# Seven unused products on TensorE at the end of the first layer's recurrence

## The chip, the cores and the metric

The kernel runs on all eight NeuronCores of one Trainium2 chip. Every core runs the same program on its own batch row (256 tokens of width 128, all in float32) with its own copy of the weights; the cores exchange nothing. A core has TensorE (PE: matrix products into PSUM, eight banks of 512 columns), VectorE (DVE), ScalarE (ACT), GpSimd (POOL), and SyncE (SP), which here only issues DMAs. The metric is the device time of the slowest core in microseconds; smaller is better.

## The reference, cut to what matters

Two layers, each an attention and a feed-forward block, each block wrapped as `x = x + layernorm(block(layernorm(x)))`:

```python
x = x + _layernorm(_L0_attn_ref(_layernorm(x), ...))   # gated delta rule, 16 heads
x = x + _layernorm(_L0_ffn_ref(_layernorm(x), ...))    # 64 small networks of 16 units each
x = x + _layernorm(_L1_attn_ref(_layernorm(x), ...))   # causal attention with distance bias
x = x + _layernorm(_L1_ffn_ref(_layernorm(x), ...))    # 8 experts, the best 2 of each token

# the end of _L0_attn_ref, and _L0_ffn_ref
h_ = o * silu(z)
h_ = h_ * rsqrt(mean(h_ * h_) + EPS) * norm_weight
out = h_.reshape(b, s, VAL_DIM) @ W_out.T

s = einsum('btd,dm->btm', x, Win) + bin_
h = relu(s[..., None] * W1 + b1)
g = einsum('btmh,mh->btm', h, W2) + b2
out = einsum('btm,md->btd', g, Wout) + bout
```

The place of the change is between the last lines of the first attention (gating, norm of the heads, product with `W_out`) and the first lines of the feed-forward block behind it.

## The kernel before, in words

Each engine has one program, written out by hand in order, and executes it strictly in that order. Engines meet only by semaphores. The eight PSUM banks are handed out by the class `Banks`: `begin(name)` takes the next bank in turn (or the one named) and makes TensorE wait until its last reader is through; `filled` tells readers that a product is there, `used` that it has been read.

The first attention works in four spans of 64 tokens (C = 0 to 3). After the recurrence, for each span: VectorE gates the output (L1436, L1438), ScalarE squares it (L1111), VectorE sums the squares (L1442), ScalarE makes the root (L1115, L1117), VectorE scales the heads (`scale_heads`, L1446, which raises `h_ready`), TensorE turns the 128 x 512 tile with four transposes (`transposed`, L341) into a bank `hT{C}`, and ScalarE copies it out (`keep_turned`, L1121).

Then the tokens are two groups g of 128. `tail_out(g)` (L610) multiplies the turned heads with `W_out` in eight accumulated products into `delta{g}`. VectorE and ScalarE normalise it and add it to `x_res` (L112, L114, L118, L120, L1457), and take the moments of the next norm; `norm_output` (L125) writes the normalised `xn` and raises `f_normed`. `ffn_norm(g)` turns it on TensorE (bank `fT{g}`), ScalarE copies it out (`keep_norm`, L974), `ffn_hidden(g)` (L631) makes eight products of 128 x 128 x 128, ScalarE applies the relu with a scale and a shift to each (L1159), and `ffn_out(g)` (L639, L643) sums a bias product and eight more. Group 0 is one step ahead of group 1, and the work of one fills waits of the other.

TensorE's order here is: `ffn_bias` (L616), spans 0 and 1 turned, `tail_out(0)`, spans 2 and 3 turned (`tail_turn(1)`), `ffn_norm(0)`, `ffn_hidden(0)`, `tail_out(1)`, `ffn_out(0)`, `ffn_norm(1)`, `ffn_hidden(1)`, and then the second attention. The banks in this stretch are taken by turn, so the place of a `begin` in the program decides which bank it gets. A product in float32 stands in the trace as two records of TensorE, a transpose as one.

Of the kernel before, what the change touches and what calls it, by code (L numbers as in the profile page):

```python
# [12 lines left out]
PART = 128  # L13
# [118 lines left out]
def sandwich(nc, ins, out):  # L132
    with ExitStack() as ctx:
        def sb(name, shape):
            return ctx.enter_context(nc.sbuf_tensor(name, shape, F32))

        def sem(name):
            return ctx.enter_context(nc.semaphore(name))

        def part_of(whole, at, *shape):  # L140
# [11 lines left out]
        banks = Banks(nc, ctx)  # L152


        ident, ones, eps = sb("ident", [PART, PART]), sb("ones", [1, PART]), sb("eps", [PART, 2])
# [7 lines left out]
        wout, win_rep = sb("wout", [PART, VT, WIDTH]), sb("win_rep", [PART, MIDS * INNER])  # L163
# [42 lines left out]
        V, Z = (sb(n, [PART, SPANS, 512]) for n in ("V", "Z"))  # L206
# [8 lines left out]
        fxn = axn = mxn = [xn[:, g, :] for g in range(2)]  # L215
# [38 lines left out]
        state, state_kept, gated, squared, summed, rooted, h_ready = (  # L254
            sem(n) for n in ("state", "state_kept", "gated", "squared", "summed", "rooted", "h_ready"))
# [68 lines left out]
        with nc.Block() as block:  # L324
            @block.tensor
            def _(pe):
# [3 lines left out]
                def begin(name, **how):  # L330

                    ps = banks.take(name, **how)
                    for sem_of, value in banks.free_at(name):
                        pe.wait_ge(sem_of, value)
                    return ps

                def transposed(name, src, n=1):

                    ps = begin(name)
                    for i in range(n):  # L340
                        last = nc.tensor.transpose(ps[:, i * PART:(i + 1) * PART], src[:, i * PART:(i + 1) * PART], ident[:])  # L341
                    last.then_inc(banks.filled(name), 1)
# [253 lines left out]
                outputs_in(2)  # L596
                outputs_in(3)

                def tail_turn(g):
                    for C in (2 * g, 2 * g + 1):  # L600
                        pe.wait_ge(h_ready, C + 1)
                        transposed(f"hT{C}", Z[:, C, :], 4)

                def tail_out(g):
                    ps = begin(f"delta{g}")
                    pe.wait_ge(scaled, 2)
                    for C in (2 * g, 2 * g + 1):
                        pe.wait_ge(*banks.used_at(f"hT{C}"))
                    for n in range(VT):
                        last = nc.tensor.matmul(ps[:, 0:WIDTH], HT[:, n, g * PART:(g + 1) * PART], wout[:, n ^ 1, :],  # L610
                                                start=(n == 0), stop=(n == VT - 1))
                    last.then_inc(banks.filled(f"delta{g}"), 1)
# [2 lines left out]
                pe.wait_ge(in_ffn, 16 * 6)  # L615
                nc.tensor.matmul(ps[0:1, 0:WIDTH], b2_col[:], wout_raw[:], start=True, stop=True  # L616
                                 ).then_inc(banks.filled("ffn_bias"), 1)
                tail_turn(0)
                tail_out(0)

                def ffn_norm(g):
                    pe.wait_ge(f_normed, g + 1)
                    transposed(f"fT{g}", fxn[g])

                def ffn_hidden(g):
                    pe.wait_ge(*banks.used_at(f"fT{g}"))
# [126 lines left out]
                def moe_shift(g):  # L753
# [2 lines left out]
                    nc.tensor.matmul(ps[:, 0:WIDTH], gatesT[g][:], be_rows[:], start=True, stop=True  # L756
                                     ).then_inc(banks.filled(f"be{g}"), 1)

                tail_turn(1)
                ffn_norm(0)  # L760
                ffn_hidden(0)
                tail_out(1)
                ffn_out(0)
                ffn_norm(1)
                ffn_hidden(1)
                attn_norm(0)
# [985 lines left out]
```

## Time and profile before

| | |
|---|---|
| time, median of 3 runs | 169.19 us (169.1 to 169.31) |
| time of the profiled execution | 169.17 us |
| span of its slowest core (core 6) | 167.4 us |
| spans of the eight cores | 166.0 to 167.4 us |
| TensorE busy with products, core 6 | 130.0 us (78%), 1714 records |
| VectorE, ScalarE, GpSimd busy | 98.7, 88.2, 45.5 us |
| mean granted TensorE clock, core 6 | 0.905 |

The span runs from the first to the last instruction of a core; the time holds 1.8 us more than the longest span. Busy times of different engines lie beside each other. The granted clock is the share of TensorE's full rate of 2.4 GHz that the chip lets it have: in this trace it has two levels, 1.00 (2.4 GHz) and 0.50 (1.2 GHz). Values between come from stretches that hold both.

### The profile page before, as it was taken

Reading aid. Unit: us, or ns where it says so; the run is one execution under the profiler, and the core shown is the slowest. Engines: PE = TensorE matmul, PEld = TensorE weight load, DVE = VectorE, ACT = ScalarE, POOL = GpSimd, SP = SyncE. Lnnn points to the kernel's source line nnn. Section 1 sums busy time; section 2 is a strip of 40 time slices with the busy share of each in tenths; the row PEclk is TensorE's granted clock in tenths of the full one; section 3 lists DMA queues with packets and bytes.
Section 4 is the critical chain, followed back from the end, with each engine's and each line's share of the span. In section 5 each row is a group of like instructions: output and inputs, shape, how many; then the busy total and the mean of one; then the engine's idle time right before and its main releaser. Section 6 shows DMA issues by size and latency. Waiting matters only on the chain.

```text
span 167.4 us, 4316 instructions; the slowest of 8 cores (166.0 to 167.4 us)
## 1 busy us (share of the span) xinstructions
PE 130.0 (78%) x1714; PEld 96.7 (58%) x1714; DVE 98.7 (59%) x293; ACT 88.2 (53%) x267; POOL 45.5 (27%) x43
## 2 busy tenths in 40 slices
PE   0680687999919999999637968997999978997930
PEld 0460641533505689888516967866987768974400
DVE  4378698999999422457951151377345454614883
ACT  4255369996303685134752549179625968522111
POOL 7100649999940993700000000000000001000020
PEclk9999558999995699999995699999999999999695
DMA  4999999803600000000000000000000000000000
GB/s 97 220 297 277 312 293 302 250 21 143 237 0 4 4 4 4 4 0 4 0 0 4 0 0 2 4 2 0 0 4 0 0 4 2 0 0 0 0 21 17
DMA packets 5416, 10.60 MB, mean 63 GB/s; under 512 B 1098, under 2 KB 3732, under 8 KB 5268
## 3 DMA queue, kind: packets, MB, share of 16 engines
q1 hardware_dynamic: 5396, 10.32, 20.5%
q8 instruction: 14, 0.23, 0.6%
q14 instruction: 6, 0.05, 0.1%
HBM read 10.19 MB, written 0.13 MB: 62 GB/s over the span
## 4 chain that ended last, share of the span: by engine, by line
PE 38%; DVE 15%; POOL 12%; ACT 11%; issue 6%; DVEq 0%; POOLq 0%
PE psum L516 7%; PE psum L708 6%; POOL M_tiles L895 5%; POOL yk_yq L904 4%; PE psum L660 4%; ACT yk_yq L1179 3%; PE psum L726 2%; PE psum L643 2%; PE psum L535 2%; PE psum L631 2%; DVE mixed L1602 2%; PE psum L500 2%; DVE yk_yq L1540 2%; PE psum L684 2%; PE psum L610 2%
## 5 line engine op out<-in xcount | busy, mean ns | idle before, releaser
L956 POOL TENSOR_SCALAR x_res<-x_res,shift 128x128 f32<-128x128 f32 x1 | 0.6, 609 | 68.4 <-DVE xn L125 68.4
L427 PE MATMUL psum<-M_tiles,xnT_pad 128*64 128x512 f32 x64 | 17.1, 652 | 1.2 <-POOL M_tiles L895 1.2
L1179 ACT ACTIVATE yk_yq<-yk_yq,least 128x128 f32<-128x128 f32 (+1 forms) x32 | 14.2, 445 | 4.6 <-DVEq L1546 4.5
L1540 DVE CUSTOM_DVE_ANT_0 yk_yq<-psum,BK 128x128 f32<-128x128 f32 (+1 forms) x32 | 10.2, 355 | 5.0 <-PE psum L684 2.7
L1373 DVE TENSOR_TENSOR psum<-psum,D 128x31 f32<-128x31 f32 (+15 forms) x31 | 10.8, 349 | 1.1
L708 PE MATMUL psum<-D,T_tiles 128*128 128x64 f32 x96 | 11.2, 274 | 0.0
L1369 DVE TENSOR_TENSOR D<-D,psum 128x31 f32<-128x31 f32 (+15 forms) x31 | 10.5, 338 | 1.1
L708 PEld LDWEIGHTS psum<-D,T_tiles 128*128 128x128 f32 x96 | 11.0, 192 | 0.0
L895 POOL TENSOR_TENSOR M_tiles<-M_tiles,wqkv 128x1024 f32<-128x1024 f32 x4 | 9.3, 2363 | 0.3 <-POOLq L889 0.3
L516 PE MATMUL psum<-V,D 64*64 64x64 f32 x256 | 9.1, 220 | 0.0
L660 PE MATMUL psum<-xnT_pad,wqkv 128*128 128x128 f32 x64 | 8.2, 280 | 1.2 <-ACT xnT_pad L974 1.2
L427 PEld LDWEIGHTS psum<-M_tiles,xnT_pad 128*64 128x64 f32 x64 | 4.2, 145 | 8.3 <-issue 7.0
L516 PEld LDWEIGHTS psum<-V,D 64*64 64x64 f32 x256 | 8.2, 135 | 1.4 <-issue 1.3
L974 ACT ACTIVATE M_tiles<-psum 128x512 f32<-128x512 f32 x7 | 4.0, 592 | 9.4 <-PE psum L535 5.7
L695 PE MATMUL psum<-ident,yk_yq 128*128 128x128 f32 x48 | 7.0, 276 | 2.0 <-ACT yk_yq L1179 2.0
L393 PE MATMUL psum<-yk_yq 64*32 64x64 f32 x128 | 3.9, 311 | 5.9 <-ACT yk_yq L1013 5.9
L660 PEld LDWEIGHTS psum<-xnT_pad,wqkv 128*128 128x128 f32 x64 | 7.5, 192 | 1.7 <-ACT xnT_pad L974 1.5
L684 PE MATMUL psum<-D 64*128 64x128 f32 x96 | 7.0, 285 | 1.0 <-DVE D L1521 1.0
L1188 ACT ACTIVATE T_tiles<-psum 128x256 f32<-128x256 f32 (+1 forms) x16 | 7.2, 477 | 0.5 <-PE psum L695 0.5
L684 PEld LDWEIGHTS psum<-D 64*128 64x128 f32 x96 | 5.8, 187 | 2.7 <-DVE D L1521 1.3
L1521 DVE COPY D<-psum 128x512 f32<-128x512 f32 x6 | 4.1, 690 | 5.6 <-PE psum L660 5.3
L695 PEld LDWEIGHTS psum<-ident,yk_yq 128*128 128x128 f32 x48 | 5.4, 143 | 3.3 <-issue 3.2
(228 smaller groups left out, 315.8 us busy)
## 6 DMA issues: line engine op xcount, KB each, us to landing
M_tiles<-in_v_taps SPq DMA_DIRECT2D x1, 2048.0 KB, 17.2
BK<-in_distance_rows SPq DMA_DIRECT2D x1, 2048.0 KB, 18.4
wqkv<-in_wv SPq DMA_DIRECT2D x1, 512.0 KB, 11.7
wz<-in_wz SPq DMA_DIRECT2D x1, 512.0 KB, 18.2
win_rep<-in_win_rep SPq DMA_DIRECT2D x1, 512.0 KB
w_out<-in_wout_rep SPq DMA_DIRECT2D x1, 512.0 KB
wout<-in_wout SPq DMA_DIRECT2D x1, 512.0 KB, 18.4
BK<-in_wp SPq DMA_DIRECT2D x1, 512.0 KB, 17.8
```

The source lines that it names most:

```text
L427: last = nc.tensor.matmul(banks.tile(f"v{C}")[side(s), :], xnT_pad[:, C * SP + tap:(C + 1) * SP + tap], by_half(wv_taps[:, tap, :], s), st ...
L516: last = nc.tensor.matmul(ps(s)[:, own(n, r)], weights(s, n, r), right[side(s), own(n, r)], start=first and (n, r) == OWN_ORDER[0], stop=l ...
L660: last = nc.tensor.matmul(ps[:, j * PART:(j + 1) * PART], w[:, c:c + PART], axT[g][:], start=True, stop=True)
L684: last = nc.tensor.matmul(banks.tile(f"s{g}{i}")[:, c:c + PART], qT[g][at, tile, :], kT[b][at, tile, :], start=True, stop=True)
L695: last = nc.tensor.transpose(ps[:, e * TOKENS + b * PART:e * TOKENS + (b + 1) * PART], probs[j % AHEAD][:, e, c], ident[:])
L708: last = nc.tensor.matmul(ps[:, head(n)], PT[:, m, b * PART:(b + 1) * PART], AV[b][:].rearrange("p j n -> p (j n)")[:, head(m)], start=(b ...
L895: nc.gpsimd.tensor_tensor(wv_taps[:, tap, :], wv_taps[:, tap, :], wqkv[:, 2 * KEYS:], ALU.mult).then_inc(v_scaled, 1)
L1179: last = nc.scalar.activation(piece, piece, ACT.Exp, scale=-1.0, bias=least[j % AHEAD][:, e:e + 1], accum_out=sums[g][:, pair(j).start + 2 ...
L1188: nc.scalar.activation(PT[:, pair(j), cols], banks.tile(f"P{g}{j}")[:] .rearrange("p (e n) -> p e n", e=2)[:, :, cols], ACT.Copy).then_inc ...
L1369: nc.vector.tensor_tensor(part, B_ch[:, r, r + 1:CH].unsqueeze(1).to_broadcast(size), T_ch[:, 0:r + 1, r].unsqueeze(2).to_broadcast(size), ...
L1373: nc.vector.tensor_tensor(below, below, part, ALU.subtract).then_inc(T_steps, 1)
L1540: last = nc.vector.tensor_tensor_reduce(probs[j % AHEAD][:, e, 0:cols], banks.tile(name)[:, e * TOKENS:e * TOKENS + cols], bias[:, pair(j) ...
```

## The change

TensorE gets seven products of 128 x 128 x 256 between `tail_out(0)` and `ffn_norm(0)`: the identity as weights and the first 256 columns of `win_rep` as the moving operand. Three stand ahead of the turn of span 2, two between spans 2 and 3, two behind span 3. They go into the bank of `fT0`, which is for that reason taken earlier in the program (so that `fT0`, `hT2` and `hT3` get banks 4, 5 and 6, where `hT2`, `hT3` and `fT0` had these three). Nobody reads them; the transpose of `ffn_norm(0)` writes over the first 128 columns of the bank and is the first thing there to raise `filled`. No semaphore is added.

```diff
-                def tail_turn(g):
-                    for C in (2 * g, 2 * g + 1):
-                        pe.wait_ge(h_ready, C + 1)
-                        transposed(f"hT{C}", Z[:, C, :], 4)
+                def turn_heads(C):
+                    pe.wait_ge(h_ready, C + 1)
+                    transposed(f"hT{C}", Z[:, C, :], 4)
...
-                tail_turn(0)
+                turn_heads(0)
+                turn_heads(1)
                 tail_out(0)
+                idle = begin("fT0")
+
+                def keep_running(n):
+                    for _ in range(n):
+                        nc.tensor.matmul(idle[:, 0:256], ident[:], win_rep[:, 0:256], start=True, stop=True)
 
                 def ffn_norm(g):
                     pe.wait_ge(f_normed, g + 1)
-                    transposed(f"fT{g}", fxn[g])
+                    if g == 0:
+                        nc.tensor.transpose(idle[:, 0:PART], fxn[0], ident[:]).then_inc(banks.filled("fT0"), 1)
+                    else:
+                        transposed("fT1", fxn[1])
...
-                tail_turn(1)
+                keep_running(3)
+                turn_heads(2)
+                keep_running(2)
+                turn_heads(3)
+                keep_running(2)
                 ffn_norm(0)
                 ffn_hidden(0)
                 tail_out(1)
```

## Rows read from the trace of the kernel before

**Rows 1.** The page, clock line of the span in 40 slices.
```profile
PEclk9999558999995699999995699999999999999695
```
**Rows 2.** Spans and mean granted clock by core.
```profile
core 0: 166.1 us, clock 0.922
core 1: 167.2 us, clock 0.925
...
core 6: 167.4 us, clock 0.905
```
**Rows 3.** Stretches, core 6: engines' busy us (records), granted clock, DMA share, GB/s.
```profile
87.00:88.00 1.00, 0.00 (x0) 0.00 (x0) 0.00 (x0) 0.96 (x3) 0.00 (x0) 0.98 0.00 0
88.00:89.00 1.00, 0.47 (x1) 0.18 (x1) 0.59 (x3) 0.03 (x1) 0.00 (x0) 0.50 0.00 0
...
94.00:95.00 1.00, 1.00 (x8) 1.00 (x7) 0.00 (x0) 0.76 (x3) 0.00 (x0) 0.61 0.00 0
...
98.00:102.00 4.00, 2.73 (x20) 2.15 (x18) 2.15 (x10) 2.45 (x10) 0.00 (x0) 1.00 0.01 2
```
**Rows 4.** Chain of waits, core 6: start us, us, engine and line.
```profile
89.37 3.78 PE psum L631 x16
93.15 2.62 PE psum L610 x16
```
**Rows 5.** Timeline of TensorE, core 6: start, us, line; idle before and its releaser.
```profile
80.90 2.02 PE L610 MATMUL psum<-wout,HT 128*128 128x128 f32 x16 [0.83 <-ACT HT L1121]
84.52 0.66 PE L341 MATMUL psum<-ident,Z 128*128 128x128 f32 x4 [1.60 <-DVE Z L1446]
86.32 0.66 PE L341 MATMUL psum<-ident,Z 128*128 128x128 f32 x4 [1.14 <-DVE Z L1446]
88.53 0.47 PE L341 MATMUL psum<-ident,xn 128*128 128x128 f32 x1 [1.56 <-DVE xn L125]
89.37 3.78 PE L631 MATMUL psum<-xnT_pad,win_rep 128*128 128x128 f32 x16 [0.37 <-ACT xnT_pad L974]
92.94 2.83 PE L610 MATMUL psum<-wout,HT 128*128 128x128 f32 x16
95.70 0.48 PE L639 MATMUL psum<-out_bias,ones 1*128 1x128 f32 x2
96.12 2.05 PE L643 MATMUL psum<-w_out,T_tiles 128*128 128x128 f32 x16
```
**Rows 6.** The same view of core 6, after the low stretch.
```profile
99.07 0.34 PE L341 MATMUL psum<-ident,xn 128*128 128x128 f32 x1 [0.90 <-DVE xn L125]
99.77 2.05 PE L631 MATMUL psum<-xnT_pad,win_rep 128*128 128x128 f32 x16 [0.37 <-ACT xnT_pad L974]
...
108.41 2.05 PE L660 MATMUL psum<-xnT_pad,wqkv 128*128 128x128 f32 x16
110.30 1.88 PE L667 MATMUL psum<-wz,xnT_pad 128*128 128x512 f32 x4
```
**Rows 7.** The same view of core 1.
```profile
89.40 3.78 PE L631 MATMUL psum<-xnT_pad,win_rep 128*128 128x128 f32 x16 [0.37 <-ACT xnT_pad L974]
...
95.46 0.48 PE L639 MATMUL psum<-out_bias,ones 1*128 1x128 f32 x2
```
**Rows 8.** The same view of core 0.
```profile
85.49 1.12 PE L341 MATMUL psum<-ident,Z 128*128 128x128 f32 x4 [1.15 <-DVE Z L1446]
...
94.30 0.48 PE L639 MATMUL psum<-out_bias,ones 1*128 1x128 f32 x2
```
**Rows 9.** The same view of core 6, products of 256 columns early in the kernel.
```profile
6.31 3.53 PE L349 MATMUL psum<-xnT_pad,wqkv 128*128 128x256 f32 x8 [0.47 <-ACT xnT_pad L974]
...
10.14 2.00 PE L349 MATMUL psum<-xnT_pad,wqkv 128*128 128x256 f32 x8
```
**Rows 10.** Timeline of ScalarE, core 6: relu of the first half.
```profile
91.54 1.51 ACT L1159 ACTIVATE T_tiles<-psum,ffn_shift,ffn_cols 128x128 f32<-128x128 f32 x4 [2.22 <-PE psum L631]
```
**Rows 11.** Timeline of TensorE, core 6: the last pair of expert products.
```profile
156.19 3.66 PE L744 MATMUL psum<-BK,xnT_pad 128*128 128x512 f32 x4
```

## The prediction, made before the change was run

> **What bounds the kernel now.** I read the page's clock line first [rows 1]: besides the start there are dips in the middle, and one stands at slices 22 to 23, some 88 to 95 us. The spans come next [rows 2]: core 6 is slowest at 167.4 us with the lowest mean clock, 0.905; core 1 has 167.2, cores 3 and 4 lie beside core 1, and core 0 belongs to a faster set at 166.1. The stretches of core 6 [rows 3] place the dip: 0.98 in the microsecond from 87, 0.50 from 88, 0.61 in the one from 94. So the clock falls at 87.96 (0.98 = 1.00 less 0.04 at half) and returns at 94.78 (0.61 = 0.50 + 0.22/2): 6.8 us at 1.2 GHz. Ahead of the fall TensorE did little [rows 5]: the product with `W_out` ends at 80.90 + 2.02 = 82.92, then come four transposes at 84.52 and four at 86.32 (0.66 each), one at 88.53, and idle times of 1.60, 1.14 and 1.56 us, all ended by VectorE. The norms set the pace there, not TensorE.
>
> What makes the dip dear is what lies in it. The chain of waits [rows 4] goes through L631 for 3.78 us and straight on through L610: from 89.37 to the start of L639 at 95.70 TensorE is the path, and about 5.4 of these 6.3 us run at half rate. At full rate sixteen records of this shape follow each other in 110.30 - 108.41 = 1.89 us [rows 6].
>
> **The change part by part.** The sum is made against the profiled execution: 169.17 us, span 167.4, 1.8 around it; the median of the runs is 169.19, the same to 0.02.
>
> *The seven products, price on TensorE.* Each is 128 x 256 in float32, two records. The trace has this form in L349, with other weights: eight records, four products, in 2.00 us at full clock and 3.53 at half [rows 9]. Less some 0.2 us until the last has drained (the records of rows 5 and 6 overlap the next start by 0.16 to 0.2), the pace is 1.80/4 = 0.45 us a product at full and 3.33/4 = 0.83 at half. At full clock: three take 1.35, two take 0.90, all seven 3.15 us.
>
> *Do they fit in the gaps?* The first three can enter behind L610's last weights at about 82.75, end at 84.1 and are drained at 84.3; the turn of span 2 starts at 84.52, set by VectorE. The two of the middle gap go from about 85.0 (84.52 + 0.66 less the drain) to 85.9, drained 86.1, against 86.32. The last two go from 86.8 to 87.7, drained 87.9, against 88.53 [rows 5]. So they cost nothing on the path: the norms of VectorE and ScalarE hide them, with 0.2, 0.2 and 0.6 us to spare. If a product took the half-clock pace, three would end at 82.75 + 2.5 + 0.2 = 85.45, 0.9 us late; that is the upper bound of this edit, priced below. The lower bound is nothing: work that nobody reads can't by itself save. I take nothing, since the clock is 1.00 in front of them, where the full pace of rows 9 applies.
>
> *The bank taken earlier.* The wait of `begin("fT0")` is now behind `tail_out(0)`. By the order of the banks it is bank 4, whose last reader is the state update of span 2, over before the heads of span 3 are even gated; `hT2` and `hT3` take banks 5 and 6, read last in the end of the recurrence (`u3`, `qs3`). All three readers are done before 80 us. Behind the wait on TensorE stand the idle products and the turn of span 2 at 84.52, so it has 4 us of cover. Nothing gained, nothing lost. The transpose of `ffn_norm(0)` is the same instruction in another bank; in front of it products of the same engine write, in order.
>
> *The clock.* After the change TensorE has from 82.9 to 87.9 us eight transposes and 3.15 us of products where it had the transposes alone; no gap ahead of L631 is longer than 0.7 us. The stretch to compare is 98 to 102 us [rows 3]: a transpose after 0.90 us of idle time, 0.37 us more, then L631 [rows 6], busy 2.73 of 4.00 us, and the clock granted is 1.00. It is what would now stand from 87.9 on, and in front of it is denser work than in the old kernel. I take it that the clock stays at 1.00 up to 95 us on every core. The trace doesn't show these products, so bounds from both sides: the dip is gone whole, or it stays whole.
>
> A rule speaks against this. The Trainium skill, "TensorE: Matmul & The Clock Gate", section "A second HAM failure mode: psum-queue depth-cycling", says that short idle times between groups of products, if frequent enough, make the clock go up and down between half and full. Gaps of 0.2 to 0.7 us do remain here; by that rule the dip could survive and the time stay at 169.2. Against it stands the stretch from 98 to 102 with its 0.90 and 0.37 us of idle time at 1.00 [rows 3, 6].
>
> *What full clock is worth, core 6.* Turn of `fT0`: from its start to that of L631 it is 89.37 - 88.53 = 0.84 at half and 99.77 - 99.07 = 0.70 at full [rows 5, 6]: -0.14. L631 and L610: 95.70 - 89.37 = 6.33 becomes 2 x 1.89 = 3.78 [rows 5, 6]: -2.55. Together -2.69; L639 starts at 93.0. *What is late next:* ScalarE's relu needs 1.51 us for each half [rows 10]; the first half is filled at 89.23 + 1.05 = 90.3, so the second is through at 93.3. `ffn_out(0)` starts at 93.0 and asks for the second half only after the bias product and four others, at 93.0 + 0.42 + 4 x 0.24 = 94.4. It stays hidden by 1.1 us. From L639 on both branches (`ffn0` and the norm of `delta1`) hang on the end of L610 and L643, so all that follows moves by the same amount. The second attention's weights left the DMA queues long before.
>
> *The other cores.* Core 1: 95.46 - 89.40 = 6.06 becomes 3.78, with the 0.14 it is -2.42, span 167.2 - 2.4 = 164.8 [rows 2, 7]. Cores 3 and 4 are like it. Core 0 falls earlier, so that the turn of span 3 takes 1.12 instead of 0.66, which is on its path (-0.46), and returns earlier [rows 5, 8]: 94.30 becomes about 92.2, span 164.0. Core 6: 167.4 - 2.7 = 164.7. The slowest is then core 1 or a like one at 164.8, so the span loses 2.6 us, not core 6's whole 2.7: 169.17 - 2.6 = **166.6 us**, 1.5% less.
>
> **The rivals.**
>
> *A dip returns later.* All that follows comes 2.6 us earlier, and the clock may fall once more where the old kernel was lucky, or on one slow core still inside L631 and L610. For it: core 6 has a short dip over L744 near the end [rows 11], the others mostly have none there. Against it: from 95 to 150 us rows 1 show only nines, over gaps like those of the norms. Price: L744's four records take 3.66 us there, where four of this width at full take 1.88 [rows 6, 11], so a short dip costs up to 1.8 us if it lies on the path: 166.9 to 168.4 us.
>
> *The products don't hold the clock.* They go in, fit, and the fall at 85 to 88 us comes anyway (the rule above). On the cores that fall early the last pairs then run at 0.83 a product: from 86.4 on core 0 two take 1.7 and drain near 88.2, against a turn due at 88.17. So 169.2, at most 0.2 more.
>
> *They are in the way.* If a product needs more than (84.4 - 82.75)/3 = 0.55 us, the three aren't through when the heads of span 2 are ready. At the half pace of 0.83 the turn of span 2 is 0.9 late, ScalarE's copy and TensorE's next pair push span 3 to about 87.9, and its copy stands in ScalarE's order ahead of the root of the next norm: some 1.6 us late in all, and with the dip still there 170.8 us. For it: `ident` as weights is loaded anew for each. Against: the pace of rows 9 at full includes a load for each record too.
>
> **How the numbers follow.** Forecast (dip gone on all cores): 0.75, with a range of its own of 166.2 to 167.0, since phases differ by core and by run. Dip returns: 0.11, 166.9 to 168.4. No hold: 0.09, 169.1 to 169.4. In the way: 0.05, 170.8. The range 166.2 to 168.2 holds the first and most of the second. A difference under 0.2% (0.34 us) can't be told from none here. Faster by more: 0.75 + 0.11 = 0.86; within it: most of the third, 0.07; slower by more: 0.05 and the worst of the third, 0.07.
>
> **What would show it.** Right: the granted clock of every core at 1.00 from 83 to 95 us; the three idle groups ending ahead of turns whose starts still lie at 84.5, 86.3 and 88.5 and are still released by VectorE; L631 to L639 in 3.8 us; every later line 2.1 to 2.7 us earlier, by core. Wrong: a clock of 0.50 anywhere in L631 or L610; a turn that starts when the idle products end and not when VectorE does; L643 waiting for ScalarE's relu; or spans that shrink less than L639 moved, which would mean a dip or a wait further on.

## The result, and the profile after

The changed kernel is slower: 175.88 us is the median of eight runs (174.84 to 179.65) against 169.34 for the kernel before (169.1 to 169.81), a ratio of 1.035 with an interval of 1.032 to 1.039. (The ratio goes by the three fast runs alone, 174.84 to 176.05, in which cores fell too; the median is that of all eight.) Forecast were 166.6 us. The profiled execution took 174.93 us.

The spans of the eight cores, beside those of [rows 2], say at once that two different things happened:

```profile
core 0: 172.4 us, clock 0.898
core 1: 163.2 us, clock 0.964
core 2: 172.9 us, clock 0.885
core 3: 164.6 us, clock 0.944
core 4: 164.7 us, clock 0.941
core 5: 163.9 us, clock 0.951
core 6: 164.8 us, clock 0.942
core 7: 173.2 us, clock 0.885
```

Five cores ended at 163.2 to 164.8, where 164.8 was forecast for the slowest; three lost 6 to 7 us against the kernel before, and the slowest core is the time. The page's clock line, now that of core 7, shows where (each digit the granted clock of one of 40 slices, in tenths); it answers [rows 1]:

```profile
PEclk9999576999996999999999999999999755558985
```

The old dip at slices 22 and 23 is gone, and a longer one stands at slices 32 to 37, some 134 to 160 us.

*The place of the change.* Timeline of TensorE, core 6 after, the columns as in [rows 5], which it answers (L609 is the old L610, L632 and L341 the turns, L642 the old L631, L650 the old L639):

```profile
80.98 2.02 PE L609 MATMUL psum<-wout,HT 128*128 128x128 f32 x16 [0.83 <-ACT HT L1136]
82.84 1.46 PE L627 MATMUL psum<-win_rep,ident 128*128 128x256 f32 x6
84.59 0.66 PE L341 MATMUL psum<-ident,Z 128*128 128x128 f32 x4 [0.30 <-DVE Z L1461]
85.09 1.03 PE L627 MATMUL psum<-win_rep,ident 128*128 128x256 f32 x4
86.40 0.66 PE L341 MATMUL psum<-ident,Z 128*128 128x128 f32 x4 [0.28 <-DVE Z L1461]
86.89 1.03 PE L627 MATMUL psum<-win_rep,ident 128*128 128x256 f32 x4
88.61 0.33 PE L632 MATMUL psum<-ident,xn 128*128 128x128 f32 x1 [0.69 <-DVE xn L125]
89.31 2.05 PE L642 MATMUL psum<-xnT_pad,win_rep 128*128 128x128 f32 x16 [0.37 <-ACT xnT_pad L989]
91.19 1.95 PE L609 MATMUL psum<-wout,HT 128*128 128x128 f32 x16
93.07 0.48 PE L650 MATMUL psum<-out_bias,ones 1*128 1x128 f32 x2
```

The products end 0.30, 0.28 and 0.69 us ahead of turns that VectorE still releases. L642 and L609 run at full rate, so L650 starts at 93.07 where L639 had started at 95.70.

*Where the time is lost.* Two cores side by side. Core 1, which didn't fall:

```profile
134.16 0.63 PE L706 MATMUL psum<-ident,yk_yq 128*128 128x128 f32 x4 [1.38 <-ACT yk_yq L1194]
134.94 0.33 PE L341 MATMUL psum<-ident,xn 128*128 128x128 f32 x1 [0.15 <-DVE xn L125]
135.15 3.76 PE L719 MATMUL psum<-D,T_tiles 128*128 128x64 f32 x32
138.96 0.36 PE L748 MATMUL psum<-wg,xnT_pad 128*128 128x8 f32 x2
139.17 1.07 PE L706 MATMUL psum<-ident,yk_yq 128*128 128x128 f32 x8
140.08 3.68 PE L719 MATMUL psum<-D,T_tiles 128*128 128x64 f32 x32
```

Core 7, which did:

```profile
135.15 0.63 PE L706 MATMUL psum<-ident,yk_yq 128*128 128x128 f32 x4 [1.39 <-ACT yk_yq L1194]
135.94 0.33 PE L341 MATMUL psum<-ident,xn 128*128 128x128 f32 x1 [0.16 <-DVE xn L125]
136.15 6.55 PE L719 MATMUL psum<-D,T_tiles 128*128 128x64 f32 x32
142.50 0.54 PE L748 MATMUL psum<-wg,xnT_pad 128*128 128x8 f32 x2
142.89 1.95 PE L706 MATMUL psum<-ident,yk_yq 128*128 128x128 f32 x8
144.63 6.93 PE L719 MATMUL psum<-D,T_tiles 128*128 128x64 f32 x32
...
154.18 3.48 PE L737 MATMUL psum<-BK,M_tiles 128*128 128x128 f32 x16
```

This is the second attention's `values(1, 0)` and `values(1, 1)` (L719, products only 64 columns wide) with the turns of the last pairs (L706) around them. The 1.38 us of idle time ahead of the first turn is a wait for ScalarE's exponentials of pair 5. Stretches of core 7 (columns as in [rows 3]) give the moments:

```profile
95.00:132.00 37.00, 32.98 (x279) 27.86 (x279) 17.64 (x79) 24.13 (x91) 0.00 (x0) 1.00 0.01 2
132.00:136.00 4.00, 2.45 (x26) 1.88 (x25) 2.17 (x10) 2.76 (x10) 0.00 (x0) 1.00 0.00 0
136.00:137.00 1.00, 1.00 (x8) 0.95 (x8) 0.75 (x5) 0.34 (x1) 0.61 (x1) 0.86 0.00 0
137.00:157.00 20.00, 20.00 (x92) 19.05 (x92) 3.99 (x17) 5.95 (x17) 0.00 (x0) 0.50 0.00 1
157.00:158.00 1.00, 1.00 (x7) 0.76 (x7) 0.30 (x1) 0.00 (x0) 0.00 (x0) 0.90 0.00 0
```

The clock falls at 136.72 (0.86 = 1.00 less 0.28 at half) and returns at 157.20, 20.5 us later, and by its records TensorE is busy throughout: the two L719 lose 6.55 - 3.76 = 2.79 and 6.93 - 3.68 = 3.25 us, the turns between them 0.9, L737 some 1.4 (3.48 for the 2.05 that sixteen such records take at full, as L643 in [rows 5]), and the rest is in the small steps between. From the turn to the end of the core it is 163.2 - 134.16 = 29.0 us on core 1 and 173.2 - 135.15 = 38.1 on core 7: 9.0 us lost. In the other two cores the fall comes at 137.32 and 136.58. In three of the eight timed runs the slowest core ended later still, at 176.0 to 177.9 us; no trace shows where the rest went.

### The profile page after: what moved, and what is told of

The parts are those of the page before. It is cut to its first block, busy times and chain, and to the rows that moved or that the text cites. A ratio compares the mean times of both kernels' runs of the same rounds, so it can differ in the third digit from the quotient of the medians.

```text
span 173.2 us, 4343 instructions; the slowest of 8 cores (163.2 to 173.2 us)
## 1 busy us (share of the span) xinstructions
PE 138.6 (80%) x1728; PEld 104.6 (60%) x1728; DVE 98.7 (57%) x293; ACT 88.8 (51%) x267; POOL 45.5 (26%) x43
## 4 chain that ended last, share of the span: by engine, by line
PE 54%; DVE 14%; ACT 9%; issue 5%; POOL 1%; DVEq 0%; POOLq 0%
PE psum L427 11%; PE psum L719 10%; PE psum L516 7%; PE psum L671 3%; ACT yk_yq L1194 3%; PE psum L737 3%; PE psum L654 2%; PE psum L535 2%; DVE mixed L1617 2%; PE psum L706 2%; PE psum L341 2%; DVE yk_yq L1555 2%; PE psum L695 2%; POOL M_tiles L910 1%; PE psum L500 1%
## 5 line engine op out<-in xcount | busy, mean ns | idle before, releaser
L427 PE MATMUL psum<-M_tiles,xnT_pad 128*64 128x512 f32 x64 | 19.0, 685 | 2.6 <-POOL M_tiles L910 2.6
L719 PE MATMUL psum<-D,T_tiles 128*128 128x64 f32 x96 | 17.3, 363 | 0.0
L719 PEld LDWEIGHTS psum<-D,T_tiles 128*128 128x128 f32 x96 | 17.1, 278 | 0.0
L1555 DVE CUSTOM_DVE_ANT_0 yk_yq<-psum,BK 128x128 f32<-128x128 f32 (+1 forms) x32 | 10.2, 355 | 5.0 <-PE psum L695 2.7
L706 PE MATMUL psum<-ident,yk_yq 128*128 128x128 f32 x48 | 7.9, 301 | 2.0 <-ACT yk_yq L1194 2.0
L975 POOL TENSOR_SCALAR delta<-mixed,n_moe_out_mv,n_moe_out_rstd 128x128 f32<-128x128 f32 x1 | 0.8, 791 | 29.4 <-ACT n_moe_out_rstd L120 29.4
L706 PEld LDWEIGHTS psum<-ident,yk_yq 128*128 128x128 f32 x48 | 6.2, 158 | 3.3 <-issue 3.2
L1570 DVE TENSOR_TENSOR M_tiles<-psum,recip 128x512 f32<-128x512 f32 x4 | 2.8, 692 | 8.5 <-PE psum L719 8.5
## 6 DMA issues: line engine op xcount, KB each, us to landing
wout<-in_wout SPq DMA_DIRECT2D x1, 512.0 KB, 15.2
```

The lines of the kernel that those rows point to most:

```text
L427: last = nc.tensor.matmul(banks.tile(f"v{C}")[side(s), :], xnT_pad[:, C * SP + tap:(C + 1) * SP + tap], by_half(wv_taps[:, tap, :], s), st ...
L706: last = nc.tensor.transpose(ps[:, e * TOKENS + b * PART:e * TOKENS + (b + 1) * PART], probs[j % AHEAD][:, e, c], ident[:])
L719: last = nc.tensor.matmul(ps[:, head(n)], PT[:, m, b * PART:(b + 1) * PART], AV[b][:].rearrange("p j n -> p (j n)")[:, head(m)], start=(b ...
L1555: last = nc.vector.tensor_tensor_reduce(probs[j % AHEAD][:, e, 0:cols], banks.tile(name)[:, e * TOKENS:e * TOKENS + cols], bias[:, pair(j) ...
```

## The experiments

The question: why does the clock fall there now, and not before? **Theory A:** the thin stretch around the 1.38 us gap (idle, transposes, then narrow products) was always able to bring a fall; whether it does depends on where the moments at which the clock can change lie against it. **Theory B:** the chip pays back a long time at full clock; three cores fell after 82 us at 1.00, and the kernel before never had more than 68 in one piece in its profiled execution.

**Fill the second gap too** (added to the changed kernel):

```diff
-                def turn(g, j):
+                def turn(g, j, idle_first=0):
                     ps = begin(f"P{g}{j}")
+                    for _ in range(idle_first):
+                        nc.tensor.matmul(ps[:, 0:256], ident[:], win_rep[:, 0:256], start=True, stop=True)
...
-                turn(1, 5)
+                turn(1, 5, idle_first=2)
```

> The changed kernel with two more unused products of 256 columns in one later gap: on TensorE ahead of the turn of pair 5 of group 1 (the 1.38 us of idle time at about 133.5 to 134.9 us), written into the bank that the turn then overwrites. They need 0.90 us, so they fit. Theory A (the clock falls where the gap of 1.38 us, the transposes around it and the narrow L719 products come together, and on which cores depends on where the chip's moments of decision fall): no core falls at 136 to 137 us, all spans 163 to 165, time 166.6 us, 0.984 of before. Theory B (a chip that has run long at full clock pays it back: the falls came after 82 us at 1.00): the falls stay, 2 to 4 cores at 172 to 174 us, time 175 to 176.

Measured: 166.88 us (166.53 to 167.5, six runs), ratio 0.987 (0.985 to 0.990); no core above 165.7 us in any run. On core 0 the full clock lasts from 57.65 us to 160.05, 102 us in one piece. Theory B falls. That A holds takes more than this one profile, as the paragraph "Where the moments lie" shows. TensorE of that core in the filled gap:

```profile
134.62 0.66 PE L708 MATMUL psum<-ident,yk_yq 128*128 128x128 f32 x4
135.11 1.03 PE L703 MATMUL psum<-win_rep,ident 128*128 128x256 f32 x4
136.56 0.66 PE L708 MATMUL psum<-ident,yk_yq 128*128 128x128 f32 x4 [0.42 <-ACT yk_yq L1196]
```

The turn still starts when ScalarE lets it, 0.42 us behind the products.

**Move the old kernel by 0.9 us** (two unused products on the path in front of `queries_keys(0, 0)` in the kernel before, its dip at 88 us kept):

```diff
                     for name, w in (("aq", wq), ("ak", wk)):
                         ps = begin(f"{name}{g}{i}")
+                        if (name, g, i) == ("aq", 0, 0):
+                            for _ in range(2):
+                                nc.tensor.matmul(ps[:, 0:256], ident[:], win_rep[:, 0:256], start=True, stop=True)
```

> The kernel before, its dip at 88 to 95 us kept, with two unused products of 256 columns in front of queries_keys(0, 0), on the path at 103 us: 0.90 us later from there on, nothing else. Theory A: cores 0, 2 and 5, where the turn behind the 1.38 us gap starts 0.4 us after a moment of decision, move to 1.3 us after it, which is where the changed kernel's cores fall (1.0 to 1.9); so some cores fall at about 137.5 us to half clock for 10 to 20 us, spans of 174 to 175, time 174 to 177. Theory B: full clock has lasted 45 us by then, as in the kernel before, so no fall; time 169.3 + 0.9 = 170.2.

Measured: five of six runs at 177.62 to 178.37 us, one at 171.07 in which no core ended above 169.3. In the six, 15 of 48 cores ended at 175.3 to 176.7 us. In the profiled execution:

```profile
core 3: 168.0 us, clock 0.943
core 4: 175.6 us, clock 0.870
core 5: 175.3 us, clock 0.881
core 6: 175.9 us, clock 0.870
core 7: 175.7 us, clock 0.869
```

Core 6, in stretches, shows the fall in the microsecond from 140, at 140.31, after only 47.8 us at 1.00 (from 92.53):

```profile
80.00:95.00 15.00, 9.97 (x59) 8.64 (x59) 6.12 (x17) 7.61 (x22) 0.00 (x0) 0.77 0.00 1
95.00:140.00 45.00, 39.36 (x333) 33.31 (x332) 21.76 (x99) 28.00 (x103) 0.61 (x1) 1.00 0.01 1
140.00:141.00 1.00, 1.00 (x9) 1.00 (x7) 0.60 (x4) 1.00 (x5) 0.00 (x0) 0.66 0.00 0
141.00:160.00 19.00, 19.00 (x88) 18.05 (x88) 3.39 (x13) 4.94 (x13) 0.00 (x0) 0.50 0.00 0
```

So the weak place isn't one that the change made: without a word of it, a kernel that is merely 0.9 us later falls there for the same 20.5 us, and Theory B has no long time at full clock to point to. The run also shows how the kernel before was spared in its profiled execution. What follows the return of the clock is a fixed amount of work, so the turn behind the gap came 43.6 to 44.8 us after it on all eight cores (138.41 - 94.78 on core 6, 137.04 - 92.23 on core 0). Here it comes 44.5 to 44.8 us after it on the four cores that don't fall and 45.2 to 45.8 on the four that do. The dip had set the clock's moments and the later work in step, and the bound lies within the 0.4 us between 44.8 and 45.2.

**The second gap filled in the kernel before,** the change left out:

> The kernel before with only the two unused products in the later gap (ahead of the turn of pair 5 of group 1). No core of the kernel before falls there. Both theories: the same time, 169.3 us within 0.3; a slower time would mean that the two products are themselves in the way and lengthen the path at 135 us.

Measured: 169.3 us (168.93 to 170.24, ten runs), ratio 1.000 (0.998 to 1.002). The two products cost nothing, and bring nothing where there is no fall. But the expectation's "no core of the kernel before falls there" is known of profiled executions only: of the 17 of the kernel before that were timed beside these on the same chip, six took 179.0 to 179.24 us, each with one or two cores at 177.3 to 177.5. None of the ten here has a core above 168.4. No trace of such an execution was kept, so it isn't shown that they fell in this gap.

**The changed kernel without its products,** other banks kept:

> The changed kernel without its seven products, the other edits kept (the earlier wait and the order of the banks fT0, hT2, hT3). Both theories: as the kernel before, 169.2 to 169.5 us, dip at 88 to 95 us back on every core, nothing at 137 us. Any other time would put part of the result on the banks.

Measured: 169.88 us in one run, spans 166.0 to 168.2, all eight cores with the dip of 6.8 us at 85 to 95 us and none at 137. The banks are not it; the 0.4 us above the expectation is one run, and its slowest core was already about 1 us late at 22 us (L400 on core 2 starts at 22.99, on core 6 of the kernel before at 22.02).

**The filled kernel, moved by 0.9 us** (both edits above on the changed kernel):

> The changed kernel with the two products in the later gap, and two more (0.90 us) on the path at about 100 us in front of queries_keys(0, 0). Theory A (the fall at 137 us needs the gap at 133 to 135 us): with that gap filled no shift of the work can bring the fall back; no core over 167, time 166.9 + 0.9 = 167.8 us. Theory B (the two products only moved the work to a lucky place): with another shift falls return on some cores, spans of 173 to 175, time 175 to 177.

Measured: 167.51 us (167.32 to 168.43, five runs), ratio 0.991 (0.987 to 0.994), no fall to 0.50 between 95 and 150 us on any core, with the shift that had brought the falls into the kernel before. The filled gap was not luck of position.

**The changed kernel once more:**

> The changed kernel as it is, on the chip of this call. Theory A: between one and five of the eight cores fall for 20.5 us at 135 to 138 us, and only cores where the turn behind the 1.38 us gap starts 0.8 to 2.4 us after a moment at which the clock can change; 174 to 178 us. Rival (those falls belonged to one chip's bad state): 166.6 us here.

Measured: 174.91 us (174.73 to 175.59, four runs). Seven of eight cores fell in the profiled execution, two more than I had allowed; the one spared ended at 164.7. On core 1 the low stretch lasted 10.2 us and cost 4 us (span 168.7), on the other six 20.5 us.

**Why so long?**

```diff
                     ps = begin(f"logits{g}")
+                    if g == 0:
+                        for _ in range(8):
+                            nc.tensor.matmul(ps[:, 0:256], ident[:], win_rep[:, 0:256], start=True, stop=True)
```

> The changed kernel with eight unused products of 256 columns ahead of moe_logits(0), between the two stretches of narrow products (L719) that run at half clock on the cores that fall: 3.6 us at full clock, on the path of every core, up to 6.7 us at half. Theory C (the clock stays low for so long because the products of 64 columns and the transposes never load the engine enough; a dense stretch brings it back): a core that falls at 137 us comes back within the eight products or right behind them, at 145 to 149 us instead of 157.8; its span is 164.7 + 3.6 + 5 to 6 = 173 to 175 us. Rival (once fallen there, the clock stays low for 20 us whatever the engine does): 157 to 158 us is still the moment, spans of 179 to 181. A core that doesn't fall: 164.7 + 3.6 = 168.3 in both.

Measured, in one run: 173.91 us; four cores fell, and came back after 6.8 us (cores 1 and 6, spans 170.5) or 10.2 us (cores 3 and 4, spans 172.1 and 172.2); the others ended at 168.2 to 169.1. Core 4:

```profile
136.00 6.46 PE L719 MATMUL psum<-D,T_tiles 128*128 128x64 f32 x32
142.25 5.97 PE L750 MATMUL psum<-win_rep,ident 128*128 128x256 f32 x16
...
149.10 3.68 PE L719 MATMUL psum<-D,T_tiles 128*128 128x64 f32 x32
```

The clock returns at 146.90, within the wide products, and the second L719 runs at full. It isn't a fixed sentence of 20 us. In the changed kernel TensorE is 100% busy from 137 to 157 us by the records and stays at 1.2 GHz, until L737 (128 columns) or L755 behind it (512 columns) runs. But the wide products aren't the only thing that brings it back. Core 1 of the run before this, in stretches and on TensorE, came back at 146.48, when only products of 64 columns and turns had run:

```profile
137.00:146.00 9.00, 9.00 (x44) 9.00 (x45) 2.98 (x16) 4.56 (x14) 0.00 (x0) 0.50 0.00 1
146.00:147.00 1.00, 1.00 (x9) 1.00 (x9) 0.13 (x1) 0.00 (x0) 0.00 (x0) 0.76 0.00 0
142.93 1.95 PE L706 MATMUL psum<-ident,yk_yq 128*128 128x128 f32 x8
144.67 4.55 PE L719 MATMUL psum<-D,T_tiles 128*128 128x64 f32 x32
```

With the wide products all four cores that fell came back within 10.2 us; without them one of fourteen did (three in the changed kernel, seven in its second run, four in the kernel moved by 0.9 us), and thirteen stayed low for 20.5 us. That the width of the products makes the difference is likely by these counts; it is not shown apart from the turns and the timing.

**Where the moments lie.** In these traces every change of a core's clock to or from 0.50 up to 165 us falls, to 0.01 us, on one evenly spaced row of moments, with a start of its own for each core and execution. Counted on from the other changes of the same core, the next moment behind the turn can be found for cores that didn't fall as well. In the six profiles with the second gap open (48 cores, with and without the dip at 88 us) it came 1.28 to 2.60 us behind the turn on all 18 cores that fell, and less than 0.93 or more than 2.64 us behind it on all 30 that didn't. That is Theory A, core by core. With the gap filled, twelve cores had a moment between 1.28 and 2.60 us, and none fell: five when the filled kernel was moved by 0.9 us, seven in the profiles that follow. In the first profile of the filled kernel there was no such core, so the moved one is the real test of the two products.

**Are all seven needed?** The filled kernel without the three ahead of span 2, `keep_running(3)` taken out, first:

> The changed kernel with the two products in the later gap, but without the first three of the seven (those ahead of the turn of span 2). The stretch from 82.9 to 84.5 us is idle again. If all seven are needed: cores whose clock fell at 85.4 us before (like core 0) fall again there, others not, slowest span 166 to 167, time 167.5 to 168.5. If the four behind the turn of span 2 are enough: as with seven, 166.9 us.

then beside the one with all seven:

> Four of the seven products (those behind the turns of spans 2 and 3) and the two in the later gap, timed beside the next one. If the first three are of no use, the same as with all seven, 166.5 to 167.0 us and no dip at 85 to 95 us on any core; if they are needed for some cores, a median 0.5 to 1.5 us above it.

> All seven and the two in the later gap, on the same chip: 166.5 to 167.2 us, ratio to before 0.983 to 0.988, no core above 168.

Measured: first 166.5 us, the median of four runs (166.4 to 166.55, and one of 169.48 in which the clock of cores 4 and 5 stood at 0.81 from 106 to 136 us); then 166.7 (ratio 0.985, 0.983 to 0.987) with four, and 166.66 (0.985, 0.983 to 0.986) with seven. No core shows a clock below 1.00 from 80 to 95 us with four. The first three are of no use in these executions. Both kernels beat the kernel before by 1.5%.

**A further gap, at 47 us.** Four unused products ahead of the first `corners`, in the filled kernel, with the two waits that stood ahead of `corners` moved behind them:

> The changed kernel with the two products in the later gap and four unused products (1.8 us) in the idle time of TensorE at 47.6 to 50.2 us, ahead of the first corners. The clock falls at 50 to 52 us on nearly every core and stays low for 3.4 or 6.8 us over L500 and L427 on the path (L500 x64 takes 1.92 us at half and 1.20 at full). Theory A: no dip at 50 to 57 us, 1 to 2 us off the slowest core, time 165.2 to 166.2 us. Rival: the moved work meets another thin stretch that the later dips had kept it clear of: one core or more falls at a new place, time over 168.

Measured: 168.49 us (167.48 to 169.54, ten runs), ratio 0.994 (0.991 to 0.997): worse than without (166.5 us on this chip with four of the seven). Only core 0 still falls to 0.50 there in the profiled execution, at 56 us, though every core stands at a third level of the clock, 0.81, for 5.5 to 15.2 us between 41 and 59 us, as they do in the second run of the changed kernel and in the moved filled one, on the same chip. But the first `corners` start at 50.4 to 52.5 us, where they had started at 50.2 to 51.3, and the spans spread up to 167.8 in the timed runs. The low stretch left, the time didn't; neither the later stretches nor the share of the 0.81 were followed up, so this stays open.

## Why the prediction was wrong, point by point

- *The seven products fit in the gaps at no cost:* right. Three were to be drained at 84.3 and ended at 84.30; idle times of 0.2, 0.2 and 0.6 us were to remain, 0.30, 0.28 and 0.69 did.
- *They hold the clock on every core:* right, 1.00 from 80 to 95 us. The rule that the prediction quotes from the Trainium skill, "TensorE: Matmul & The Clock Gate", section "A second HAM failure mode: psum-queue depth-cycling" (by it 169.2 us), doesn't show here: gaps of 0.3 to 0.7 us stood at full clock.
- *Full clock is worth 2.69 us on core 6, spans fall to 164.8:* right in size. L642 to L650 took 3.76 us against 3.78, the turn to L642 0.70 against 0.70, and of the five cores that didn't fall 3, 4 and 6 ended 2.6, 2.4 and 2.6 us earlier, for 2.4, 2.4 and 2.7 forecast. Core 1 ended 4.0 us earlier, but in this execution it also had no low stretch at 50 us, which is luck. The 164.0 of core 0 can't be judged, as it fell.
- *The bank and ScalarE's relu cost nothing:* right. The idle products start at 82.84, on L609's heels, and on core 6 the relu is through at 93.46 (forecast 93.3) and L654 starts at 93.49 without a wait.
- *"A dip returns later":* this is the step that failed. The forecast took all later work to move by the same 2.6 us and put nothing in its sum for a new fall of the clock; as a rival this had a chance of 0.11 and a price of up to 1.8 us. It happened on three of eight cores, then on seven of eight, and cost 9.0 us on core 7 (136.72 to 157.20 us at half clock). Three errors are in it. First, "from 95 to 150 us rows 1 show only nines, over gaps like those of the norms" was read as proof that the stretch is safe. It proved that it was safe at the places where the old dip had put it; the experiment that moved it by 0.9 us took that away. Second, "all that follows moves by the same amount" holds for the work and not for the clock, whose moments of change don't move with the program. Third, the price came from a dip that fell on wide products and ended in 3.4 us (L744); over the narrow products of the second attention (L719, the old L708) it mostly didn't come back until L737 or L755 (the old L726 and L744). The dip I should have priced is one over the thinnest stretch that follows, with all that must run until the clock is back.
- *Slowest core counts:* I gave one case to eight cores. With a fall that hits each core in about half of its executions (14 of 24 in the three profiles that have the open gap and no dip ahead of it), a run in which all eight are spared is rare: none of the twelve timed runs of the changed kernel was below 174.7 us.

That the moments run on by themselves is what the Trainium skill says, in "TensorE: Matmul & The Clock Gate", section "What's actually happening": the activity monitor's window is free-running and doesn't reset when a kernel starts. The traces agree: relative to the turn behind the gap, the fall came 1.3 to 2.6 us later by core, over 18 falls in four profiles, and between 136.2 and 140.5 us from the start. It is neither a fixed distance from the work nor a fixed time from the start.

## What to carry to other kernels

A stretch at full clock in a trace says only that this execution was not caught there: before taking out a dip, fill the later thin stretches on TensorE's path too (idle time, transposes and narrow products together), since the dip may be what keeps them in step with the clock's moments. To test for it, move the kernel by a microsecond of work on the path and look at the clock of all cores; a risk that each core runs by itself counts eight times, because the slowest one is the time.

## What the runs showed of the hardware that was not expected

- TensorE can be busy without a pause and stay at half clock: 20.0 of 20 us busy by its records, mostly with products of 64 columns and turns, 1.2 GHz throughout, 9.0 us lost. With eight products of 256 columns in the middle the clock was back after 6.8 to 10.2 us on four cores of four; without them it stayed low for 20.5 us on thirteen of fourteen, and one came back after 10.2.
- A low stretch ties the later work to the moments at which the clock can change: from the return of the clock at 92 to 95 us, the turn came 43.6 to 44.8 us later on all eight cores of the kernel before, whose falls were spread over 2.6 us. Taking it out left each core to its own chance.
- The kernel before isn't safe either. In 10 of its 31 executions timed beside the experiments on two chips one or two cores ended at 174.7 to 178.3 us, some 8 to 12 above their usual 166 to 167; none of the 35 executions with the second gap filled on the same chips has a core above 168.4. So filling that gap seems to remove those as well, though no trace shows where they fell.
- With the seven in place, two more unused products, 0.90 us of work in a gap of 1.38, stand between a ratio of 1.035 to the kernel before and one of 0.985 to 0.987.
